# Rotated q/k made in token layout, row maxima split earlier, expert tiles summed singly, tail re-ordered

**Profiler page.** One profiled execution on the slowest core, in us unless ns is written; L12 is line 12 of the kernel. 1 busy time (PEld: TensorE's weight loads), 2 busy tenths in 40 slices (PEclk: granted clock), 3 DMA queues, 4 the chain that ended last, 5 costly groups with the idle time before them and its releaser, 6 DMA issues.

```text
span 378.8 us, 7083 instructions
## 1 busy us (share of the span) xinstructions
PE 304.5 (80%) x2598; PEld 122.0 (32%) x2614; DVE 246.5 (65%) x427; ACT 214.8 (57%) x439; POOL 121.2 (32%) x234
## 2 busy tenths in 40 slices
PE   3986876948989889989878987898998776987762
PEld 2441332411333332333333432333333221443330
DVE  4577358685888778888797877687861445242444
ACT  4544427127577677877768674867782323552540
POOL 4571126134148154252350034005121100120723
PEclk9985588975999999999999996999998688976997
DMA  7451023040150110200200110011000000000000
GB/s 220 127 180 32 2 89 120 2 167 3 43 192 21 43 45 3 66 21 4 84 2 3 44 45 0 3 43 44 3 3 1 2 28 0 3 28 0 0 29 29
DMA packets 20326, 16.80 MB, mean 44 GB/s; under 512 B 2458, under 2 KB 19652, under 8 KB 20292
## 3 DMA queue, kind: packets, MB, share of 16 engines
q1 hardware_dynamic: 20144, 15.95, 13.4%
q10 hardware_dynamic: 148, 0.39, 0.3%
HBM read 8.80 MB, written 7.34 MB: 43 GB/s over the span
## 4 chain that ended last, share of the span: by engine, by line
PE 51%; DVE 23%; ACT 7%; issue 7%; POOL 6%; DMA 3%; SPq 1%; DVEq 0%; ACTq 0%; POOLq 0%
PE pv L558 14%; DVE pmax L945 11%; PE ring L500 8%; PE ring L617 8%; PE st L538 7%; DVE x L1002 5%; POOL prob L1135 3%; PE ring L506 3%; ACT prob L743 3%; DMA x_sb<-in_L_attn_x 2%; PE ring L567 2%; ACT prob L783 2%; PE ring L457 1%; ACT xh L688 1%; PE ring L610 1%
## 5 line engine op out<-in xcount | busy, mean ns | idle before, releaser
L743 ACT ACTIVATE prob<-st 128x512 f32<-128x512 f32 x288 | 157.3, 598 | 82.3 <-PE st L538 81.3
L945 DVE TENSOR_REDUCE pmax<-ring 128x2 f32<-128x1024 f32 (+2 forms) x144 | 171.3, 1220 | 47.3 <-PE ring L500 46.3
L558 PE MATMUL pv<-prob,vg 128*32 128x256 f32 (+2 forms) x1152 | 94.4, 412 | 1.2
L1135 POOL TENSOR_SCALAR_AFFINE_SELECT prob<-prob 128x512 f32<-128x512 f32 x64 | 39.6, 638 | 166.5 <-ACT prob L743 166.4
L500 PE MATMUL ring<-ks,qs 48*128 48x128 bf16 (+2 forms) x640 | 60.3, 278 | 17.4 <-DVE pmax L945 14.9
L538 PE MATMUL st<-qs,ks 51*128 51x512 bf16 (+3 forms) x384 | 65.5, 342 | 4.5 <-ACT prob L743 4.4
L1002 DVE SCALAR_TENSOR_TENSOR x<-ring,onehot,x 128x128 f32<-128x128 f32 x96 | 25.9, 343 | 32.8 <-PE ring L617 32.8
L500 PEld LDWEIGHTS ring<-ks,qs 48*128 48x128 bf16 x640 | 21.3, 96 | 68.1 <-issue 34.2
L558 PEld LDWEIGHTS pv<-prob,vg 128*32 128x32 f32 x1152 | 24.7, 111 | 38.5 <-issue 27.6
L617 PE MATMUL ring<-wffn_g,h2t 128*128 128x512 f32 x56 | 32.0, 707 | 3.2 <-DVE x L1002 2.7
L538 PEld LDWEIGHTS st<-qs,ks 51*128 51x128 bf16 x384 | 21.9, 96 | 26.0 <-ACT prob L743 14.1
(11 more groups left out here) (151 smaller groups left out, 263.5 us busy)
## 6 DMA issues: line engine op xcount, KB each, us to landing
parts_dram<-parts SPq DMA_DIRECT2D x8, 384.0 KB, 2.9
qs<-parts_dram SPq DMA_DIRECT2D x28, 96.0 KB, 2.1
ks<-parts_dram SPq DMA_DIRECT2D x28, 96.0 KB, 2.2
parts_dram<-parts SPq DMA_DIRECT2D x8, 256.0 KB, 2.8
x_sb<-in_L_attn_x SPq DMA_DIRECT2D x4, 256.0 KB, 5.9
rope_sb<-in_rope SPq DMA_DIRECT2D x2, 512.0 KB, 6.9
parts_dram<-parts SPq DMA_DIRECT2D x8, 128.0 KB, 2.6
out_x<-x SPq DMA_DIRECT2D x3, 256.0 KB, 2.3
```

The source lines that it names most:

```text
L558: last = pe.matmul(pv[VW * s:VW * s + VW, a:z], vg[par][:, j, s, :], prob[:, f % PB, col + a - off:col + z - off], start=(b in (0, NBLO)), ...
L743: nc.scalar.activation(prob[:, n % PB, :], st[:, n % SB, :], ACT.Exp, scale=SCALE).then_inc(p_ready, 1)
L945: nc.vector.tensor_reduce(dst, src, AX_X, ALU.max).then_inc(dve_took, 1)
L1135: nc.gpsimd.affine_select(out=d, in_=d, compare_op=ALU.is_ge, fill=0.0, base=0, pattern=[[0, GH], [1, P]], channel_multiplier=-1).then_inc ...
```

**Starting point.**

| what | value |
|---|---|
| median of 3 runs | 381.09 us (380.68 to 381.5) |
| profiled execution | 380.52 us, span 378.8 us, granted TensorE clock 0.895 |
| TensorE matmuls busy | 304.5 us (80%) |
| VectorE busy | 246.5 us (65%) |
| ScalarE busy | 214.8 us (57%) |
| GpSimd busy | 121.2 us (32%) |
| L524, transposes of the split maxima (`mx`), x16 | 3.7 us busy, 9.9 us idle ahead of them, of it 9.5 behind GpSimd's `msp` L1124 |
| L617, expert matmuls, x56 | 32.0 us busy, 3.2 us idle ahead of them, of it 2.7 behind VectorE's L1002 |
| L1002, expert sums on VectorE, x96 | 25.9 us busy, 343 ns each on average |
| loads of the rope tables | x2, 512 KB each, 6.9 us to landing |
| chain that ended last | PE 51%, DVE 23%, ACT 7%, issue 7%, POOL 6%, DMA 3% |

**Reference program.**

```python
x = L0_attn_x                                            # (2, 1024, 128)
mod = (_silu(L0_c) @ L0_wmod).reshape(2, 6, 1, -1)
sa, ca, ga, sb, cb, gb = (mod[:, i] for i in range(6))   # ga, gb: sign * max(|.|, 0.25)
h = _layernorm(x) * (1 + ca) + sa
q, k, v = h @ Wq, h @ Wk, h @ Wv                         # 16 heads of width 8
q, k = _apply_rope(q), _apply_rope(k)                    # pairs (even, odd): t * cos + t_rot * sin
attn = softmax(where(causal, q @ k.T / 8 ** 0.5, -inf))
x = x + ga * ((attn @ v) @ Wo)
h = _layernorm(x) * (1 + cb) + sb
idx = argmax(h @ sign(tile_sigs).T)                      # one of 8 experts for each token
x = x + gb * (h @ W[idx] + b[idx])
```

**Modification.**

- The projection of q and k is made with tokens on partitions, four matmuls of 256 columns a chunk; the turned copy of the weights is gone. VectorE multiplies by cos and sin from a table of 64 KB in place of 1 MB, GpSimd adds, and TensorE transposes the result (`rt`). The first rest of the three-part split is taken by VectorE for all chunks.
- Group 0 gets only the first half of its stacks by matmul; its second half comes by way of DRAM like the other groups' stacks. Chunk 3's `x` and projection move behind the first ten fills, with two more units.
- GpSimd splits the second-half maxima of group u+1 between the fifth and sixth mask of group u, where it did so behind the eighth.
- VectorE sums one expert tile at a time, even experts into x2 and odd ones into `odd_sum`, and adds the two; before, it went through two tiles in turns.
- In group 7 the expert tiles sit at other beats, and the second norm of chunk 2 and its transposes move among the fills; the last chunk's norm goes to VectorE, and AFTER has another order.

```diff
-BEFORE = [("small",), ("mod",), ("x", 0), ("q", 0), ("x", 1), ("k", 0), ("v", 0), ("q", 1), ("gates",), ("k", 1), ("v", 1)]
-BEFORE += [("sel", LO, pair, ten) for pair in range(2) for ten in range(2)]
+BEFORE = [("small",), ("mod",), ("x", 0), ("qk", 0), ("x", 1), ("v", 0), ("qk", 1), ("gates",), ("rt", 0), ("v", 1), ("rt", 1)]
+BEFORE += [("sel", pair, ten) for pair in range(2) for ten in range(2)]
 BEFORE += [("unit", 0, n) for n in range(NLO)]
-BEFORE += [("sel", HI, pair, ten) for pair in range(2) for ten in range(2)]
-BEFORE += [("x", 2), ("unit", 0, 5), ("unit", 0, 6), ("q", 2), ("k", 2), ("mx", 0, LO), ("unit", 0, 7), ("v", 2), ("unit", 0, 8),
-           ("x", 3), ("unit", 0, 9), ("unit", 0, 10)]
-GAP = [("unit", 0, 16), ("unit", 0, 17), ("q", 3), ("k", 3), ("unit", 1, 0), ("v", 3), ("unit", 1, 1), ("mx", 0, HI), ("unit", 1, 2),
-       ("sums", 0, LO), ("unit", 1, 3), ("unit", 1, 4)]
-GAP_PV = {("unit", 0, 16): 0, ("unit", 0, 17): 1, ("q", 3): 2, ("unit", 1, 0): 3}
-STAGES = ("heads", "wo", "xt", "scores", "choice", "bias")
-STAGES_AT = {(4, 2): ("heads", 0), (4, 4): ("wo", 0), (4, 11): ("xt", 0), (4, 12): ("scores", 0), (4, 14): ("choice", 0), (4, 16): ("bias", 0),
-             (5, 2): ("heads", 1), (5, 4): ("wo", 1), (5, 11): ("xt", 1), (5, 12): ("scores", 1), (5, 14): ("choice", 1), (5, 16): ("bias", 1),
-             (7, 12): ("heads", 2), (7, 13): ("wo", 2),
-             (7, 2): ("y", 0, 0), (7, 3): ("y", 0, 1), (7, 6): ("y", 0, 2), (7, 7): ("y", 0, 3),
-             (7, 8): ("y", 1, 0), (7, 9): ("y", 1, 1), (7, 14): ("y", 1, 2), (7, 15): ("y", 1, 3)}
-AFTER = [("xt", 2), ("scores", 2), ("choice", 2), ("bias", 2), ("sums", LAST, HI), ("y", 2, 0), ("heads", 3), ("wo", 3), ("y", 2, 1), ("y", 2, 2), ("y", 2, 3),
-         ("xt", 3), ("scores", 3), ("y", 3, 2), ("choice", 3), ("y", 3, 3), ("bias", 3), ("y", 3, 0), ("y", 3, 1)]
+BEFORE += [("x", 2), ("qk", 2), ("mx", 0, LO), ("unit", 0, 5), ("unit", 0, 6), ("rt", 2), ("unit", 0, 7), ("v", 2), ("unit", 0, 8)]
+GAP = [("unit", 0, 14), ("unit", 0, 15), ("x", 3), ("unit", 0, 16), ("unit", 0, 17), ("qk", 3), ("unit", 1, 0), ("unit", 1, 1), ("mx", 0, HI), ("v", 3),
+       ("unit", 1, 2), ("rt", 3), ("sums", 0, LO), ("unit", 1, 3), ("unit", 1, 4)]
+GAP_PV = {("unit", 0, 14): 0, ("x", 3): 1, ("unit", 0, 16): 2, ("unit", 1, 0): 3}
+STAGES_AT = {(4, 2): [("heads", 0)], (4, 4): [("wo", 0)], (4, 11): [("xt", 0)], (4, 12): [("scores", 0)], (4, 14): [("choice", 0)], (4, 16): [("bias", 0)],
+             (5, 2): [("heads", 1)], (5, 4): [("wo", 1)], (5, 11): [("xt", 1)], (5, 12): [("scores", 1)], (5, 14): [("choice", 1)], (5, 16): [("bias", 1)],
+             (7, 0): [("y", 0, 0)], (7, 1): [("y", 0, 1)], (7, 3): [("y", 0, 2)], (7, 5): [("y", 0, 3)], (7, 7): [("y", 1, 0)], (7, 9): [("y", 1, 1)],
+             (7, 11): [("heads", 2)], (7, 12): [("y", 1, 2), ("wo", 2)], (7, 15): [("y", 1, 3)], (7, 17): [("xt", 2)]}
+AFTER = [("scores", 2), ("pv", 13), ("pv", 14), ("choice", 2), ("pv", 15), ("bias", 2), ("sums", LAST, HI), ("y0", 2, 0), ("heads", 3), ("y", 2, 0),
+         ("wo", 3), ("y", 2, 2), ("y", 2, 1), ("xt", 3), ("scores", 3), ("y", 2, 3), ("choice", 3), ("y", 3, 2), ("bias", 3), ("y", 3, 0), ("y", 3, 3), ("y", 3, 1)]
+SUMS_AFTER = [("unit", 5, 8), ("unit", 6, 8)]
+MOMENTS_AFTER = [("unit", 5, 10), ("unit", 6, 10)]
+NORM_AT = {4: 18, 5: 18, 7: 30}
 
 
...
-                if c == 0:
-                    sp.dma_start(wqkv[:, 2 * D:3 * D], wv).then_inc(wv_in, 16)
+            sp.dma_start(rope_sb[:], rope).then_inc(rope_in, 16)
+            sp.dma_start(wqkv[:, 2 * D:3 * D], wv).then_inc(wv_in, 16)
...
             store_parts(0)
-            sp.wait_ge(const_done, 4)
+            store_parts(1)
+            load_stacks(0, HI)
+            load_maxima(0, LO)
             load_stacks(1, LO)
-            load_maxima(0, LO)
-            store_parts(1)
...
-                    pe.wait_ge(wturn_ready, 2)
-                pe.matmul(bank(BANKS[m][0]), wqkv[:, D * ten:D * ten + D], ht[c % 2][:], start=True, stop=True)
-                pe.matmul(bank(BANKS[m][1]), wturn[:, D * ten:D * ten + D], ht[c % 2][:], start=True, stop=True).then_inc(filled, 1)
+                if c == 3:
+                    pe.wait_ge(p_ready, NFLO)
+                for t in range(CT):
+                    last = pe.matmul(bank(BANKS[m][t // 2])[:, 2 * D * (t % 2):2 * D * (t % 2 + 1)], ht[c % 2][:, P * t:P * t + P],
+                                     wqkv[:, 0:2 * D], start=True, stop=True)
+                    if t == 1:
+                        last.then_inc(qk_half, 1)
+                last.then_inc(filled, 1)
...
+            def rotated_transposes(c):
+                m = ("rt", c)
+                claim(m)
+                pe.wait_ge(added, 2 * c + 2)
+                for ten in range(2):
+                    for t in range(CT):
+                        last = pe.transpose(bank(BANKS[m][ten])[:, P * t:P * t + P], roped[:, t, D * ten:D * ten + D], ident[:])
+                last.then_inc(filled, 1)
...
+                    if u in NORM_AT and NORM_AT[u] <= n < NORM_AT[u] + CT:
+                        second_norm((4, 5, 7).index(u), n - NORM_AT[u])
                     probabilities(u, n)
-            for t in range(CT):
-                second_norm(2, t)
-            modulated(2)
+            copy_choice(2)
             copy_sums(LAST, HI)
-            copy_choice(2)
...
+            def rotate(c):
+                tile0, m = CT * (c % 2), ("qk", c)
+                if c == 0:
+                    dve.wait_ge(rope_in, 16)
+                for h in range(2):
+                    if h:
+                        dve.wait_ge(*full(m))
+                    else:
+                        dve.wait_ge(qk_half, c + 1)
+                    if c:
+                        dve.wait_ge(added, 2 * (c - 1) + h + 1)
+                    cos, sin = [rope_sb[:, w, tile0 + 2 * h:tile0 + 2 * h + 2, :] for w in range(2)]
+                    both = bank(BANKS[m][h]).rearrange("p (t h d) -> p t h d", t=2, d=DK)
+                    turned = rot_b[:, h, :, :].rearrange("p t (h d) -> p t h d", d=DK)
+                    nc.vector.tensor_tensor(rot_a[:, h, :, :].rearrange("p t (h d) -> p t h d", d=DK), both,
+                                            cos.rearrange("p t (o d) -> p t o d", o=1).broadcast_to([P, 2, 2 * HEADS, DK]), ALU.mult)
+                    for odd in range(2):
+                        last = nc.vector.tensor_tensor(turned[:, :, :, odd:DK:2], both[:, :, :, 1 - odd:DK:2],
+                                                       sin[:, :, odd:DK:2].rearrange("p t (o d) -> p t o d", o=1).broadcast_to([P, 2, 2 * HEADS, DK // 2]), ALU.mult)
+                    last.then_inc(dve_took if h else rot_ready, 1)
+
+            def first_rests(c):
+                m = ("rt", c)
+                for ten in range(2):
+                    dve.wait_ge(part1, 2 * c + ten + 1)
+                    if c:
+                        dve.wait_ge(part3, 2 * (c - 1) + ten + 1)
+                    last = nc.vector.tensor_tensor(resid[:, ten, :], bank(BANKS[m][ten]), parts[:, c % 2, ten, 0, :], ALU.subtract)
+                    last.then_inc(dve_took if ten else res1, 1)
...
+            def last_norm():
+                dve.wait_ge(rstd2, 4)
+                dve.wait_ge(*full(("xt", 2)))
+                for t in range(CT):
+                    last = nc.vector.tensor_scalar(xh[:, t, :], x2[3][:, t, :], mv[7][:, t, 0:1], rstd[7][:, t:t + 1], ALU.subtract, ALU.mult)
+                last.then_inc(xh2_ready, 1)
...
-            def add_experts(e, t0):
-
-                pair = Y_DVE.index((e, t0)) // 2
+            def add_experts(e, t):
+
+                i, m, x2_tile, odd = Y_DVE.index((e, t)), ("y", e, t), x2[e][:, t, :], odd_sum[:, Y_DVE.index((e, t)) % 2, :]
                 dve.wait_ge(*taken(("bias", e)))
                 dve.wait_ge(oh_ready, e + 1)
+                dve.wait_ge(*full(m))
                 for k in range(EXPERTS):
-                    for t in (t0, t0 + 1):
-                        m = ("y", e, t)
-                        if k == 0:
-                            dve.wait_ge(*full(m))
-                        else:
-                            dve.wait_ge(acc_step, 14 * pair + 2 * (k - 1) + (t - t0) + 1)
-                        nc.vector.scalar_tensor_tensor(out=x2[e][:, t, :], in0=bank(BANKS[m][k // 4])[:, P * (k % 4):P * (k % 4) + P],
-                                                       scalar=onehot[e][:, t, k:k + 1], in1=x2[e][:, t, :],
+                    y = bank(BANKS[m][k // 4])[:, P * (k % 4):P * (k % 4) + P]
+                    if k > 1:
+                        dve.wait_ge(acc_step, 8 * i + k - 1)
+                    if k == 1:
+                        nc.vector.tensor_scalar(odd, y, onehot[e][:, t, 1:2], None, ALU.mult).then_inc(acc_step, 1)
+                    else:
+                        dst = odd if k % 2 else x2_tile
```

(110 more changed lines are left out.)

194 lines of the change are left out of this document (90 added, 104 removed).

**Predicted.** No engine is full throughout; a chain passing between TensorE, VectorE, GpSimd and ScalarE bounds the kernel. Gains of 7 + 5 + 5 + 5 = 22 us give 359 us, 8 times in 10 between 349 and 371.

**Outcome.** Run time went down by 6.3%.

The kernel after takes 356.79 us (median of 4 runs, 354.34 to 358.31) against 380.88 us before (4 runs, 378.30 to 381.50): a ratio of 0.937, 95% interval 0.930 to 0.944. The profiled execution took 357.50 us, with a span of 355.8 us.

A forecast was written before the change was run, and what follows sets the result against it.

The forecast's parts named there:

- the passages between groups: Between head groups: splitting second-half row maxima earlier ends TensorE's 1.34 us wait; about 1.0 us for each of seven, some 7 us.
- the start: Before and in group 0: VectorE's waits for x and second-half stacks, 8.8 us together, shrink; 5 us counted.
- group 7: Expert tiles in the last group: single tiles let TensorE's fills and VectorE's 3.72 us of sums overlap; 5 us counted.
- the tail: Between 334.9 and 345.2 us: chunk 2's norm and transposes move among the fills, taking out 5 us.
- The feared trip through DRAM: Group 0's second half comes 6 us later from DRAM; part of the strongest way to slower, 387 us (slower: 0.05).
- its way to a slower kernel: Single tiles' dependent steps and group 0's DRAM route outweigh gains from passages and tail: 387 us; slower given 0.05.
- the dependent steps of the single tiles: Group 7 and tail expert sums: twelve single tiles each take 1 us longer, 12 us; part of the 387 us case.

**Why the sum was right and two of its four terms were not.**

The forecast was 359 us, the sum of 7 us from the passages between groups, 5 us from the start, 5 us from group 7 and 5 us from the tail. Measured were 356.79 us, a gain of 24.1 us (380.88 before). That the total came out so close is in part luck: the terms for group 7 and the start were too small, the one for the tail was a cost counted as a gain, and groups 4 and 5, which no term named, became 2.3 us longer.

**The main cause is the single expert tiles.** Put into the kernel before and nothing else, they brought 377.81 us down to 363.18 (ratio 0.961, 0.950 to 0.972). Before, TensorE filled two tiles of a pair of ring banks each, and VectorE then took 3.97 us for both, so neither ran ahead of the other. With one tile at a time TensorE fills the second pair while VectorE empties the first: idle TensorE in group 7 fell from 9.24 to 2.12 us. Nearly half of the gain there was no wait at all: the granted clock of that stretch rose from 0.80 to 0.92, between the levels of 1.2 and 2.4 GHz, and the same matmuls took 33.63 us in place of 39.22. The forecast's step was that single tiles let the two engines overlap, counted at 5 us; it was right in its mechanism and mis-sized: group 7 shrank by 12.7 us with the tiles alone and by 11.8 us with the whole change. It counted the waits and left out that the matmuls behind a wait run slower. In the chain of the kernel before, four expert matmuls right behind a wait of 2.69 us for VectorE took 3.55 us, and the next four 1.93 us:

```profile
309.76 3.55 PE ring L617 x4
313.63 1.93 PE ring L617 x4
```

The Trainium skill, "TensorE: Matmul & The Clock Gate", section "What's actually happening", says that the clock is gated by how busy TensorE has recently been; the traces of group 7 agree, with 0.80 where it idled 9.24 of 48.46 us (before) and 1.00 where it idled 2.36 of 33.44 us (single tiles, split and new start, but the old order). The idle share alone does not set it: in group 4 before TensorE idled 5.73 of 34.10 us at 1.00, in group 5 after 3.92 of 37.72 us at 0.82.

**The passages between groups were read rightly.** The forecast said that GpSimd's split of the row maxima, behind its last mask, made TensorE wait 1.34 us, and counted 1.0 us a passage. Undisturbed passages became 0.94 to 0.97 us shorter, and 0.95 us each in groups 2 and 3 with the earlier split as the only edit; that kernel took 371.32 us against 377.81 (ratio 0.985, 0.976 to 0.994). The forecast's 7 us lie inside that interval, 2.3 to 9.2 us.

**The start was read rightly and counted a little low.** The forecast counted 5 of the 8.8 us that VectorE waited for x and for group 0's second-half stacks. Both waits went, and group 0 ended 9.7 us earlier, one passage of it included; with the old start put back, the rest of the change kept, the kernel took 362.91 us, so the start is worth about 6.1 us in the end. The feared trip through DRAM did not hold up group 0: the first unit of its second half followed straight on VectorE's rotation of chunk 2, at 41.48 us where it was 44.17.

**The tail is the step that failed.** The forecast counted 5 us for it, because chunk 2's norm moved among the fills. The tail became 1.0 us shorter, and that came out of group 7: with the norm put back behind the fills the kernel took 356.22 us, the same time, group 7 shorter by 3.4 us and the tail longer by 3.2 us. Worse, the new order has a price. With single tiles, split and new start kept, but the old places of group 7's tiles and the old order of the tail, the kernel took 346.42 us (0.917 of before, 0.909 to 0.926), 10.4 us less than the whole change; in the two traces 6.9 us lie in the stretches that the order touches, from group 5's end on (102.70 and 95.77 us). TensorE's idle time there differs by 1.4 us only (18.64 and 17.20), while nearly the same matmuls (558 and 557) took 84.06 and 78.57 us, at clocks of 1.00, 0.87 and 0.84 in group 6, group 7 and the tail against 1.00, 1.00 and 0.90. So most of the price is again the clock. Two new waits are seen in the trace; whether they are what lowers the clock is not shown. One is where tiles placed in the first beats make TensorE wait for VectorE at a bank, the other in the tail, at chunk 3's norm, which the change moved from ScalarE to VectorE. The timeline of the kernel after:

```profile
276.50 1.98 PE L639 MATMUL ring<-wffn_g,h2t 128*128 128x512 f32 x4 [1.30 <-DVE odd_sum L1045]
...
330.87 2.98 DVE L1005 TENSOR_SCALAR xh<-x,mv,rstd 128x128 f32<-128x128 f32 x4 [2.88 <-POOL rstd L1293]
331.17 2.60 POOL L1286 TENSOR_TENSOR prob<-prob 128x512 f32<-128x512 f32 x3 [0.33 <-ACT prob L812]
...
334.00 1.09 PE L614 MATMUL st<-ident,xh 128*128 128x128 f32 x4 [5.11 <-DVE xh L1005]
```

and the own view of the norm's line L1005, durations in ns as least, median and most:

```profile
L1005 DVE TENSOR_SCALAR xh<-x,mv,rstd x4: 347/745/1382, 330.9 to 333.2; 128x128 f32<-128x128 f32 x4
...
  PE st L614: 5.1, 1
```

TensorE stood 5.1 us, at first with VectorE for GpSimd's `rstd`, until 330.87 us, and then for four operations of 128x128 that took 2.98 us in all; ScalarE had needed 1.65 us for them. Three of them fall into GpSimd's additions L1286 (331.17 to 333.77 us) and take up to 1.38 us; the shortest of the four took 0.35. The Trainium skill, "SBUF — State Buffer", section "Who interferes with whom", says that VectorE and GpSimd share a pair of SBUF ports under an exclusive lock, and that `tensor_scalar` can enter the modes that need it; these rows agree. No run took this norm alone back to ScalarE, so what it costs is not shown.

**A cost that the forecast did not see.** The change also postpones the sums of the second norm of chunks 0 and 1 behind later units. ScalarE then waited four times for GpSimd's shift, 7.3 us, where the trace of before lists no wait. With these sums taken at once, the kernel took 350.47 us (342.30 to 352.57), and that wait fell to 4.1 us. That the wait is the cause is not shown: TensorE's idle time in groups 4 and 5 was longer there (9.41 us, 8.27 in the whole change), and the gain is in faster matmuls. The forecast sought its way to a slower kernel elsewhere, on the dependent steps of the single tiles, where VectorE needed about 2.6 us a tile, and on the trip through DRAM; the steps that did cost time were the new order and perhaps these sums.

By whole executions the pieces don't add up: singles (14.6 us) and split (6.5 us) alone, and the start by leaving it out (6.1 us), less the new order (10.4) and the postponed sums (6.3), leave 10.5 us and not 24.1. Each is a difference of medians that move by several us with the clock, also in stretches that an edit does not touch. By stretches of the traces they do add up. The span lost 23.0 us: 9.7 in the start and group 0, 2.9 in groups 1 to 3, 12.8 from group 5's end on, less 2.3 given back in groups 4 and 5. That last stretch, 115.49 us before, took 99.59 with the single tiles alone, 95.77 with split and new start besides, and 102.70 with the new order on top. Why the clock fell in groups 4 and 5 was not settled.

**What to carry to other kernels.**

Where one engine fills a buffer for two tiles and another empties both, look at who is idle while the other works: handing over one tile at a time was worth more here (14.6 us) than any other part of the change, though it added an instruction a tile. When a gap on TensorE closes, count the matmuls behind it at the higher clock too; here that was 5.6 us beside 7.1 us of gaps. And a re-ordering that comes along with such a change is to be timed by itself: here it made the stretches that it touches 6.9 us longer.

**What was not expected of the hardware.**

The same kernel's executions spread by more than most single edits: the kernel before ran from 374.94 us at a mean granted clock of 0.922 to 382.92 us at 0.883, and the one with the norm's sums at once from 342.30 us (0.948) to 352.57 us (0.902). Group 5 has the same matmuls in every trace and took 33.82 us at a clock of 0.95 (the split alone) and 37.72 us at 0.82 (the whole change).

Four equal operations of VectorE on 128x128 took 0.35 to 1.38 us while GpSimd added tiles in SBUF; GpSimd's own three additions took 2.60 us there, as they did elsewhere in the trace (2.60 and 2.61 us), so VectorE alone paid.
